# Half of each fold moved from VectorE to GpSimd in a spectral-attention and SwiGLU layer

### Which function is being tuned?

```python
xn = _layernorm(x, axis=-1)                       # x: (32, 2048, 1024) float32
x = x + attn(xn) + ffn(xn)
...
def attn(query):                                  # 16 heads of 64
    q, k, v = proj(query, Wq, bq), proj(query, Wk, bk), proj(query, Wv, bv)
    q_freq, k_freq, v_freq = (jnp.fft.rfft(t, axis=2) for t in (q, k, v))
    q_energy = jnp.abs(q_freq).mean(axis=-1)
    _, idx = jax.lax.top_k(q_energy, 64)
    ...                                           # softmax over the 64 gathered frequencies
    out_freq = broadcast(q_freq.mean(axis=2))     # and set at idx to attn * v_top.real
    return jnp.fft.irfft(out_freq, n=2048, axis=2) @ Wo + bo
...
def ffn(x):                                       # HIDDEN 3072, int weights * 1/127
    h = jax.nn.silu(x @ wg.T) * (x @ wu.T)
    return h @ wd.T
```

### Which lines change?

Pool gets its own branch for "fold": it forms `q0 - q3`, `q1 - q2`, and from these two the final difference and sum. VectorE keeps `q0 + q3`, `q1 + q2` and what follows from the sums. Two waits go across: Pool overwrites `q2` only when VectorE has read it (`(s, 0)`), and VectorE overwrites `q0` and `q1` only when Pool has read them (`(s, 1)`). The dft on TensorE, the copies of its results on ScalarE and Pool's bias loads wait for both engines' fold 3.

```diff
--- before.py
+++ after.py
@@ -585,6 +585,21 @@
                     for c in range(8):
                         cast_wq(0, c)
                     e.dma_start(out=wo, in_=wo_in).then_inc(C["wo"].sem, C["wo"].tick("wo"))
+            elif k == "fold":
+                b, i = s[1:]
+                q0, q3, q1, q2 = (xft[i + 4 * j] for j in range(4))
+                e.wait_ge(T.sem, T.at(("turn", b, 12 + i)))
+                if b and i == 0:
+                    e.wait_ge(A.sem, A.at(("norm", b, 15)))
+                if G.n:
+                    e.wait_ge(G.sem, G.n)
+                e.tensor_tensor(out=fold_t[2], in0=q0, in1=q3, op=ALU.subtract).then_inc(G.sem, G.tick((s, 0)))
+                e.wait_ge(V.sem, V.at((s, 0)))
+                e.tensor_tensor(out=q2, in0=q1, in1=q2, op=ALU.subtract).then_inc(G.sem, G.tick((s, 1)))
+                e.wait_ge(G.sem, G.n)
+                e.tensor_tensor(out=q3, in0=fold_t[2], in1=q2, op=ALU.subtract).then_inc(G.sem, G.tick((s, 2)))
+                e.wait_ge(G.sem, G.n)
+                e.tensor_tensor(out=q2, in0=fold_t[2], in1=q2, op=ALU.add).then_inc(G.sem, G.tick(s))
             elif k == "down" and s[2:5] == (1, 1, 1) and s[5] >= 3 and s[1] + 1 < NB:
                 e.wait_ge(T.sem, T.at(s))
                 if s[5] == 3:
@@ -606,6 +621,7 @@
                     if b == 0:
                         e.wait_ge(A.sem, A.at(("norm", 0, 15)))
                     e.wait_ge(V.sem, V.at(("fold", b, 3)))
+                    e.wait_ge(G.sem, G.at(("fold", b, 3)))
                     e.dma_start(out=brow, in_=brow_in).then_inc(C["brow"].sem, C["brow"].tick(("brow", b)))
                     e.dma_start(out=bo_t, in_=bo_in).then_inc(C["brow"].sem, C["brow"].tick(("bo", b)))
                 if c == 7:
@@ -912,25 +929,21 @@
                 if b and i == 0:
                     e.wait_ge(A.sem, A.at(("norm", b, 15)))
                 own()
+
                 e.tensor_add(fold_t[0], q0, q3)
-                e.tensor_sub(fold_t[2], q0, q3)
                 e.tensor_add(fold_t[1], q1, q2).then_inc(V.sem, V.tick((s, 0)))
                 own()
-                e.tensor_sub(q2, q1, q2).then_inc(V.sem, V.tick((s, 1)))
-                own()
+                e.wait_ge(G.sem, G.at((s, 1)))
                 e.tensor_add(q0, fold_t[0], fold_t[1])
-                e.tensor_sub(q1, fold_t[0], fold_t[1])
-                e.tensor_sub(q3, fold_t[2], q2).then_inc(V.sem, V.tick((s, 2)))
-                own()
+                e.tensor_sub(q1, fold_t[0], fold_t[1]).then_inc(V.sem, V.tick((s, 2)))
                 if i == 3:
-                    e.tensor_add(q2, fold_t[2], q2)
                     e.wait_ge(A.sem, A.at(("turn", b, 12)))
                     e.tensor_add(a0.unsqueeze(2), xnT[:, :, 0:1], xnT[:, :, 512:513])
                     e.tensor_sub(c0.unsqueeze(2), xnT[:, :, 0:1], xnT[:, :, 512:513])
                     e.tensor_sub(d0.unsqueeze(2), xnT[:, :, 1024:1025],
                                  xnT[:, :, 1536:1537]).then_inc(V.sem, V.tick(s))
                 else:
-                    e.tensor_add(q2, fold_t[2], q2).then_inc(V.sem, V.tick(s))
+                    V.tab[s] = V.n
             elif k == "dft":
                 b, c = s[1:]
                 if c == 0:
```

### What does the profiler show before the change?

The page is one execution under the profiler, slowest core; times in us unless marked ns, Lnnn a source line. Parts: engine busy times, 40 slices in busy tenths (PEclk is TensorE's granted clock), DMA queues, the critical chain, the costliest instruction groups (busy, mean ns, idle before and its releaser), DMA issues.

```text
span 2779.9 us, 37309 instructions; the slowest of 8 cores (2760.8 to 2779.9 us)
## 1 busy us (share of the span) xinstructions
PE 2693.6 (97%) x13264; PEld 1220.8 (44%) x13264; DVE 944.6 (34%) x1561; ACT 627.1 (23%) x1012; POOL 232.5 (8%) x485
## 2 busy tenths in 40 slices
PE   2999999999999999999999999999999999999999
PEld 1444443444444444444444444444444444444443
DVE  6363212332436222233343712223243452212112
ACT  5332300222142220022113232012212423101100
POOL 3002100220000210011000010001000011000000
PEclk9999999999999999999999999999999999999999
DMA  6869765676543755566561262553455134362245
GB/s 170 126 101 159 154 160 165 159 165 206 165 108 73 187 160 156 189 174 178 186 155 59 66 208 96 183 175 133 163 174 138 39 137 143 129 214 84 70 145 171
DMA packets 129561, 404.87 MB, mean 146 GB/s; under 512 B 15579, under 2 KB 15708, under 8 KB 128422
## 3 DMA queue, kind: packets, MB, share of 16 engines
q1 hardware_dynamic: 76622, 244.50, 26.9%
q0 software_dynamic: 25680, 100.29, 18.9%
q10 hardware_dynamic: 27080, 57.69, 5.9%
HBM read 412.25 MB, written 67.12 MB: 172 GB/s over the span
## 4 chain that ended last, share of the span: by engine, by line
PE 91%; DMA 5%; DVE 2%; issue 1%; ACT 0%; POOL 0%; DVEq 0%; POOLq 0%; SPq 0%; ACTq 0%
PE bank L766 45%; PE bank L783 22%; PE bank L721 8%; PE bank L799 4%; PE bank L690 4%; DMA wd_t<-wd_s 3%; PE bank L825 2%; DMA xf<-wp 1%; PE bank L677 1%; PE bank L801 1%; PE bank L787 1%; PE bank L704 1%; PE bank L866 1%; PE bank L735 1%; PE bank L858 0%
## 5 line engine op out<-in xcount | busy, mean ns | idle before, releaser
L766 PE MATMUL bank<-xnT,gu_t 128*128 128x512 bf16 x6144 | 1347.0, 379 | 0.0
L766 PEld LDWEIGHTS bank<-xnT,gu_t 128*128 128x128 bf16 x6144 | 595.6, 98 | 710.4 <-issue 6.2
L783 PE MATMUL bank<-wd_t,hreg 128*128 128x512 bf16 x3072 | 692.3, 380 | 11.3 <-DMA wd_t<-wd_s 10.9
L1076 DVE TENSOR_TENSOR hreg<-silu_t,bank 128x512 bf16<-128x512 bf16 x384 | 260.7, 685 | 887.4 <-PE bank L766 641.8
L1200 ACT ACTIVATE silu_t<-bank 128x512 bf16<-128x512 f32 x384 | 222.5, 593 | 1014.5 <-PE bank L766 1007.2
L783 PEld LDWEIGHTS bank<-wd_t,hreg 128*128 128x128 bf16 x3072 | 289.8, 98 | 367.3 <-issue 44.2
L1084 DVE TENSOR_TENSOR stg<-stg,bank 128x512 f32<-128x512 f32 x128 | 82.2, 684 | 522.1 <-PE bank L801 522.1
L721 PE MATMUL bank<-wqet,hreg 128*128 128x512 bf16 x1024 | 226.9, 379 | 1.0 <-issue 1.0
L721 PEld LDWEIGHTS bank<-wqet,hreg 128*128 128x128 bf16 x1024 | 98.4, 98 | 115.6 <-issue 3.3
L1132 ACT ACTIVATE xf<-stg,sm 128x1024 bf16<-128x1024 f32 x64 | 79.4, 1241 | 280.6 <-POOL sm L580 280.6
L690 PE MATMUL bank<-gu_t,xf 128*128 128x512 bf16 x512 | 116.1, 382 | 6.3 <-DVE sm L930 6.1
(11 more groups left out here) (149 smaller groups left out, 1198.9 us busy)
## 6 DMA issues: line engine op xcount, KB each, us to landing
wd_t<-wd_s SPq DMA_DIRECT2D x192, 512.0 KB, 4.5
gu_t<-gu_s SPq DMA_DIRECT2D x120, 512.0 KB, 4.3
gu_t<-gu POOLq DMA_DIRECT2D x72, 512.0 KB, 7.0
stg<-x SPq DMA_DIRECT2D x64, 512.0 KB, 5.0
stg<-x SPq DMA_DIRECT2D x128, 256.0 KB, 5.2
out<-stg ACTq DMA_DIRECT2D x128, 256.0 KB, 5.8
xf<-wp_s POOLq DMA_DIRECT2D x20, 768.0 KB, 5.6
gu_s<-gu_t ACTq DMA_DIRECT2D x24, 512.0 KB, 4.6
```

Source lines behind the costliest of these rows:

```text
L766: m = e.matmul(bank[w][:, :], gus[place][:, i, c, :], xnT[:, c, half * 1024 + tq * 512:half * 1024 + tq * 512 + 512], start=(c == 0), stop ...
L783: m = e.matmul(bank[w][:, :], hT[:, 4 * j + h, t * 128:(t + 1) * 128], wds[place][:, h, :], start=(j == 0 and h == 0), stop=(j == 5 and h ...
L1076: e.tensor_mul(hT[:, hc, tq * 512:(tq + 1) * 512], silu[tq % 2], bank[bk(s, 1)][:, :]).then_inc(V.sem, V.tick(s))
```

### How long did it take before?

| what | before |
|---|---|
| time, median of 3 runs | 2776.82 us (2775.56 to 3269.47) |
| the profiled execution's own time | 2781.43 us |
| its span, slowest core (range of cores) | 2779.9 us (2760.8 to 2779.9) |
| TensorE matmul busy | 2693.6 us, 97% |
| VectorE busy | 944.6 us, 34% |
| ScalarE busy | 627.1 us, 23% |
| Pool busy | 232.5 us, 8% |
| granted TensorE clock, by core | 0.998 to 0.999 |
| chain that ended last | PE 91%, DMA 5%, DVE 2%, issue 1% |

### Faster or slower?

Change in run time: +0.75%.

| what | before | after |
|---|---|---|
| time, median | 2776.82 us | 2799.65 us |
| ratio to the kernel before (95% interval) | 1 | 1.0075 (1.0061 to 1.0089) |
| the profiled execution's own time | 2781.43 us | 2800.61 us |
| its span, slowest core (range of cores) | 2779.9 us (2760.8 to 2779.9) | 2799.1 us (2784.6 to 2799.1) |
| VectorE busy | 944.6 us | 956.5 us |

The kernel is 22.8 us slower by the medians and 20.8 us by the ratio (17 to 25 us by its interval). The medians hold some executions that were disturbed by a lower granted clock on one die, which the ratios leave out. In both profiled executions the granted clock is 0.997 to 0.999 on every core. The first dft product begins 17.8 us later on the mean of the eight cores (69.0 and 86.8 us).

A forecast was written before the change was run, and what follows sets the result against it. TensorE, busy nearly without a break after its first 69 us, was taken as the bound, so only batch 0's opening counts: 7.4 us for folds 0 to 2 plus 5.6 for fold 3 make 13, giving 2790 us, range 2779 to 2801.

The forecast's parts named there:

- The opening is the place, and a delay there passes to the end: Batch 0's opening: a chain of VectorE, Pool, ScalarE and TensorE, the only place where a delay passes straight to the end.
- One Pool instruction takes 2.15 us, taken between bounds of 1.23 and 2.45: Pool's four fold instructions: 2.15 us each, between VectorE's f32 rate of 1.23 us and twice that, 2.45.
- Folds 0 to 2 cost 2.5 us each, 7.4 together, as Pool overruns its 6.63 us of idle time: Batch 0's folds 0 to 2: Pool's four take 9.1 us against 6.63 idle, so each next norm starts 2.5 us late.
- Pool's path alone sets the delay, and VectorE is relieved: Batch 0's folds: delay counted from Pool's four instructions only; VectorE loses four 0.69 us instructions per fold.
- The last fold costs 5.6 us, as Pool is still issuing weights: Batch 0's fold 3: Pool issues weight loads until 65.62 us, ends at 74.7; the dft 5.6 us later (1.9 to 6.8).
- The folds of batches 1 to 3 cost 0, as several down steps lie behind them: Batches 1 to 3: folds lie among down products with several steps to spare, so they count 0.
- the way: Down products: VectorE, waiting for Pool, is late with sums that free PSUM banks, perhaps 1 us for each of three batches.

### Why was the prediction right in direction and short in size?

The change costs 22.8 us by the medians and 20.8 by the ratio (1.0075, 1.0061 to 1.0089). The main cause is batch 0's opening, where norms (the normalization of token tiles) and folds (the sums and differences that the change split) alternate and TensorE has little else to do before the first product of the transform ("dft"). There Pool takes over 2 us for each instruction that took VectorE 0.69, and both engines reach the next norm 3.2 us or more too late. With the split in batch 0 alone the kernel took 1.0072 (1.0048 to 1.0096) of the time before; with the split in batches 1 to 3 alone 1.0012 (0.9994 to 1.003). The first dft product began at 85.9 to 87.5 us instead of 68.5 to 69.6. I predicted 2790 us, 13 us more than before, with a range of 2779 to 2801. The median of 2799.65 lies in the range by little, and partly by luck: part of what filled it (the sharing below, a shorter idle time at the first fold) was in no term.

- *The opening is the place, and a delay there passes to the end.* Right. With the split in batch 0 alone the dft began some 18 us later, and the kernel took 20 us longer (13 to 27).
- *One Pool instruction takes 2.15 us, taken between bounds of 1.23 and 2.45.* Right for Pool alone: 2.12 us, measured where VectorE stood still. Too low for Pool beside VectorE: 2.35, 2.63 and 2.39 us for the first, third and fourth, 9.5 us for the four where 4 x 2.15 is 8.6.
- *Folds 0 to 2 cost 2.5 us each, 7.4 together, as Pool overruns its 6.63 us of idle time.* The largest mis-sized term: 4.8, 3.3 and 3.3 us, 11.4 together. At fold 0 Pool's idle time before was only 4.99 us, 1.6 less; I had read the later folds' figure and used it for all three. The other 0.8 us per fold is the sharing: Pool's four, from the first start to the last end, took 0.8 us longer beside VectorE's second pair than when that pair was held back. So 7.4 + 1.6 + 2.4 = 11.4.
- *Pool's path alone sets the delay, and VectorE is relieved.* Pool's path did end last, but by little. VectorE came late by nearly as much: its statistics began 8.8 us after the fold's start instead of 5.6, as it waited 4.2 us for Pool's second difference and then spent 1.9 us more in its own last instruction (2.60 us instead of 0.69). That faster Pool instructions, without sharing, would have freed both follows from these waits, but no run showed it.
- *The last fold costs 5.6 us, as Pool is still issuing weights.* 6.4 measured, so near, but for a weaker reason than I gave. With the weight issues moved behind the fold, Pool began 2.2 us earlier and TensorE's wait fell by 1.1 us only, because Pool's first difference then ran beside VectorE's second sum and both took 2.6 us.
- *The folds of batches 1 to 3 cost 0, as several down steps lie behind them.* Wrong: 3.2 us in the trace (3.3 by the time, with an interval that holds zero). I named the way, VectorE late with the sums that free PSUM banks (where TensorE's results lie until they are added up), at 1 us per batch, but left it out of the 13. It is what happened: TensorE waited three times 1.1 us for those sums, on each of the eight cores. The first fold of each later batch lies behind the fifth of six steps of a group of down products, so one step is left until the sums ("finish"), and VectorE in the kernel after spends 8 us in that fold. When VectorE was held back further, until Pool had done all four, these waits grew from 3.2 to 18.2 us.

The three measured terms, 11.4, 6.4 and 3.2 us, make 21.0, near the 20.8 of the ratio.

The kernel before already held a sign of the sharing that the sum left out. Pool's tiny norm instruction in L580 took 0.23 us nearly always, but up to 0.61 where it ran beside the start of a fold on VectorE (min/median/max ns):

```profile
L580 POOL TENSOR_SCALAR sm<-sm x64: 234/234/609, 10.4 to 1997.1; 128x1 f32<-128x1 f32 x64
```

This is the place of the late finish in batch 1's turns, in the timeline of the changed kernel (start, length, instruction, idle before and its releaser):

```profile
685.39 2.13 POOL L596 TENSOR_TENSOR stg<-xf 128x1024 bf16<-128x1024 bf16 x1 [23.79 <-PE bank L693]
686.13 1.94 DVE L933 TENSOR_TENSOR stg<-xf 128x1024 bf16<-128x1024 bf16 x1
...
691.64 2.62 DVE L938 TENSOR_TENSOR xf<-stg 128x1024 bf16<-128x1024 bf16 x1
...
694.43 2.49 DVE L1106 SCALAR_TENSOR_TENSOR stg<-bank,stg 128x512 f32<-128x512 f32 x4 [0.17 <-DVE xf L938]
...
695.27 1.89 PE L800 MATMUL bank<-wd_t,hreg 128*128 128x512 bf16 x8 [1.07 <-DVE stg L1106]
```

L933 and L938 are the fold's first and last VectorE instructions, lengthened beside Pool's; L1106 is the finish right behind, and TensorE's down product (L800) stands 1.07 us for it.

### What carries over to other kernels?

Before giving half of an engine's work to a second one, look where the receiver's time would end. Here Pool was idle 92% of the span. But in the opening, where nearly all of the cost fell, its own tiny norm instructions were next in its queue, and 4.99 to 6.63 us of idle time could not take four instructions of 2.1 us or more. Look also for places where one half waits for the other in the middle, and for times in which both engines would read two operands from SBUF at once: here VectorE first waited for Pool and then ran beside it, and its path to the next norm became 3.2 us longer. A split without these was not tried. Read the slack at every place of a repeated step, the first one too, not at one and multiply.

### What did the runs show of the hardware?

Pool's two-operand bf16 instruction on 128x1024 elements took 2.12 us alone, VectorE's 0.69: a ratio of 3.1. The Trainium skill's "GPSIMD Engine Reference", section 3.1, tells a ratio of 1.96 for an f32 add of 2048 elements. In these traces VectorE's bf16 form takes 0.69 us where its f32 form takes 1.23 for the same count, and against the f32 form Pool's 2.12 would be a ratio of 1.7. No run here timed an f32 add of that size on Pool.

When both engines read two operands from SBUF at the same time, both took longer: VectorE's 0.69 us became 2.60 and Pool's 2.12 became 2.63, and both fell back when they ran one after the other. VectorE's instruction on eight elements took 2.08 us instead of 0.17 beside Pool's fourth. The norm's statistics, which read one operand, took 1.29 us for two beside Pool's fourth instruction, as before. The Trainium skill's "SBUF — State Buffer", section "Who interferes with whom", says that a VectorE instruction with two SBUF inputs contends with a GpSimd instruction that reads SBUF, and one with a single SBUF input outside the 2-port modes does not. These traces agree, with 2.60 us for the first kind and an unchanged 1.29 for the second.
